# Gated cross-attention block: x read transposed and split on load instead of normalised and turned on TensorE

**Profiler page.** One profiled execution on the slowest core, in us unless ns is written; L12 is line 12 of the kernel. 1 busy time (PEld: TensorE's weight loads), 2 busy tenths in 40 slices (PEclk: granted clock), 3 DMA queues, 4 the chain that ended last, 5 costly groups with the idle time before them and its releaser, 6 DMA issues. The chain is left out here.

```text
span 1360.7 us, 32788 instructions
## 1 busy us (share of the span) xinstructions
PE 1321.2 (97%) x10864; PEld 1117.5 (82%) x10864; DVE 1078.5 (79%) x2889; ACT 863.8 (63%) x2928; POOL 730.2 (54%) x766
## 2 busy tenths in 40 slices
PE   7989899999999999999999999999999999999988
PEld 6887788878888887888888887878888888888867
DVE  5437879798887979798887978888797979889764
ACT  5227485775848586675848586675848577575842
POOL 0103564655656565655656565565656466565641
PEclk9999999999999999999999999999999999999999
DMA  7822102020200202020110302020110202010000
GB/s 263 240 76 66 32 2 78 10 63 24 58 28 13 73 1 63 24 63 24 47 39 0 85 1 63 24 63 24 35 50 1 85 1 63 24 63 23 17 17 31
DMA packets 53074, 66.48 MB, mean 49 GB/s; under 512 B 23024, under 2 KB 29168, under 8 KB 52976
## 3 DMA queue, kind: packets, MB, share of 16 engines
q1 hardware_dynamic: 52976, 65.52, 16.2%
HBM read 40.87 MB, written 24.64 MB: 48 GB/s over the span
## 5 line engine op out<-in xcount | busy, mean ns | idle before, releaser
L796 ACT ACTIVATE probs<-probs,neg_max 128x120 f32<-128x120 f32 x1024 | 390.4, 388 | 27.3 <-DVE neg_max L1064 27.3
L1355 POOL TENSOR_TENSOR probs<-probs,recip 128x960 f32<-128x960 f32 x128 | 229.2, 1791 | 209.3 <-DVE recip L1075 209.3
L1060 DVE SCALAR_TENSOR_TENSOR probs<-mask_in,score_bank 128x120 f32<-128x120 f32 x1024 | 213.8, 271 | 123.1 <-PE score_bank L461 95.3
L402 PE MATMUL rotating<-xnt_or_act,w_query 128*128 128x256 f32 x1536 | 197.3, 285 | 5.3 <-DVE xnt_or_act L1046 5.3
L402 PE MATMUL rotating<-w_gate,mixed_gate 128*128 128x512 f32 x768 | 194.9, 403 | 6.7 <-DVE xs L1086 3.8
L796 ACT ACTIVATION_READ_ACCUMULATOR probs<-probs,neg_max 128x1 f32 x1024 | 197.7, 193 | 0.0
L402 PEld LDWEIGHTS rotating<-xnt_or_act,w_query 128*128 128x128 f32 x1536 | 188.7, 191 | 10.0 <-ACT query_t L788 7.9
L402 PE MATMUL rotating<-w_proj,attn_t 128*128 128x512 f32 x768 | 194.2, 402 | 1.5 <-DVE xnt_or_act L1046 1.5
L402 PE MATMUL rotating<-w_value,xnt_or_act 128*128 128x512 f32 x720 | 178.2, 396 | 0.0
L402 PE MATMUL rotating<-mixed_key,w_key 128*128 128x512 f32 x720 | 174.5, 394 | 0.0
L1064 DVE TENSOR_REDUCE neg_max<-probs 128x4 f32<-128x480 f32 x256 | 167.2, 653 | 8.8
(11 more groups left out here) (129 smaller groups left out, 2255.2 us busy)
## 6 DMA issues: line engine op xcount, KB each, us to landing
xs<-in_x_dram SPq DMA_DIRECT2D x64, 256.0 KB, 2.8
out_dram<-gated SPq DMA_DIRECT2D x64, 256.0 KB, 3.0
value_scratch<-gated SPq DMA_DIRECT2D x16, 240.0 KB, 2.6
mask_in<-in_mask_dram SPq DMA_DIRECT2D x16, 240.0 KB, 2.7
keys_t<-key_scratch SPq DMA_DIRECT2D x16, 240.0 KB, 3.5
values<-value_scratch SPq DMA_DIRECT2D x16, 240.0 KB, 3.8
probs<-in_ctx_t_dram SPq DMA_DIRECT2D x6, 480.0 KB, 7.1
key_scratch<-query_t SPq DMA_DIRECT2D x12, 240.0 KB, 4.9
```

The costliest lines, as they stand in the source:

```text
L402: mm = pe.matmul(bank, stationary(a, c), moving(b, c), start=(i == 0), stop=(i == MATMULS - 1))
L796: e = act.activation(probs[:, t % 2, head, :], probs[:, t % 2, head, :], ACT.Exp, bias=neg_max[:, t % 2, head:head + 1], accum_out=sums[:, ...
L1060: z = dve.scalar_tensor_tensor(out=probs[:, t % 2, head, :], in0=neg_dist[:, t, :], scalar=SLOPES[head], in1=score_banks[j][:, g * NK:(g + ...
L1355: pool.tensor_tensor(part, part, recip[:, t % 2, heads].unsqueeze(2).to_broadcast((P, H // 2, NK)), ALU.mult)\
```

**Starting point.**

| what | value |
| --- | --- |
| time, median of 3 runs | 1359.54 us (1358.67 to 1360.37) |
| the profiled execution | 1362.47 us, of which the span in the trace is 1360.7 us |
| TensorE matmul (PE) busy | 1321.2 us, 97% of the span |
| TensorE weight load (PEld) busy | 1117.5 us, 82% |
| VectorE (DVE) busy | 1078.5 us, 79% |
| ScalarE (ACT) busy | 863.8 us, 63% |
| GpSimd (POOL) busy | 730.2 us, 54% |
| mean granted TensorE clock | 0.995 of full speed |
| HBM traffic | 40.87 MB read, 24.64 MB written, 48 GB/s over the span |
| DMA queue of loads and stores | 16.2% of 16 engines' span |
| GpSimd's rest of a split, 128x512 (`xnt_or_act<-square,xnt_or_act`) | 1292 ns each |
| ScalarE's read of a query bank (`query_t<-rotating`) | 600 ns each |
| VectorE's rest of a turned tile / its normalisation | about 681 / 684 ns each |

**Reference program.**

```python
def _layernorm(x, axis=-1, eps=1e-05):
    m = jnp.mean(x, axis=axis, keepdims=True)
    v = jnp.var(x, axis=axis, keepdims=True)
    return (x - m) / jnp.sqrt(v + eps)

# x (16, 512, 512) float32, ctx (16, 120, 512) float32; 16 heads of 32
# cross-attention: query = _layernorm(x), keys = values = ctx
Q = (query @ W_q.T).reshape(b, q_len, NUM_HEADS, HEAD_DIM).transpose(0, 2, 1, 3)
K = (keys @ W_k.T).reshape(b, k_len, NUM_HEADS, HEAD_DIM).transpose(0, 2, 1, 3)
V = (values @ W_v.T).reshape(b, k_len, NUM_HEADS, HEAD_DIM).transpose(0, 2, 1, 3)
scores = jnp.einsum('bhqd,bhkd->bhqk', Q, K) * scale
dist = (query_pos[:, :, None] - key_pos[:, None, :]).astype(scores.dtype)
scores = scores - _slopes(NUM_HEADS)[None, :, None, None] * dist[:, None, :, :]
scores = jnp.where(mask[:, None, :, :] == 0, -jnp.inf, scores)
m = jnp.max(scores, axis=-1, keepdims=True)
e = jnp.exp(scores - m)
attn = e / (1.0 + jnp.sum(e, axis=-1, keepdims=True))
out = jnp.einsum('bhqk,bhkd->bhqd', attn, V).transpose(0, 2, 1, 3).reshape(b, q_len, DIM) @ W_o.T

# token-mix feed-forward, on _layernorm of its input
x_prev = jnp.concatenate([jnp.zeros((B, 1, C), x.dtype), x[:, :-1, :]], axis=1)
xr = mu_r * x + (1.0 - mu_r) * x_prev
xk = mu_k * x + (1.0 - mu_k) * x_prev
r = jax.nn.sigmoid(xr @ W_r.T)
k_act = jnp.square(jax.nn.relu(xk @ W_k.T))
ffn = r * (k_act @ W_v.T)

x = x + tanh(g_xattn[0]) * attention(_layernorm(x), ctx)
x = x + tanh(g_ffn[0]) * feed_forward(_layernorm(x))
```

**Patch.** The first norm is taken apart. The mean is moved into the query weight: on chip, in the prologue, eight matmuls with a matrix of 1/512 give the column mean of the weight, VectorE subtracts it and the weight is split again. The factor 1/std is moved behind the product: GpSimd makes it, a small store and a broadcast load lay it out as a row over all partitions, and VectorE multiplies it in as it reads a query bank (`query_out`, now on VectorE). x comes a second time from memory already transposed (`x_t`, laid out by the host as the other transposed inputs are), ScalarE and GpSimd split it from SBUF, and the tiles for the statistics come in a third load of x. `normalise1`, `turn1`, `turn1_out` and `turn1_low` are gone; the query product takes 512 tokens at a time. The order of steps on all engines is written anew, banks are given out differently, and the prologue loads x and its statistics between the weights, its loop over context chunks written out.

```diff
...
-    ("turn2", 0, 0), ("gate", 3, -1), ("proj", 2, 0), ("turn1", 1, 1),
-    ("value", 3, -1), ("proj", 3, 0), ("query", 0, 1), ("query", 1, 1), ("query", 2, 1), ("query", 3, 1),
+    ("proj", 0, 0), ("value", 0, -1), ("value", 1, -1), ("proj", 1, 0), ("gate", 2, -1), ("value", 2, -1),
+    ("gate", 3, -1), ("proj", 2, 0), ("value", 3, -1), ("proj", 3, 0),
+    ("query", 0, 1), ("query", 1, 1), ("query", 2, 1), ("query", 3, 1),
 )
...
-SPARE_BANKS = {("turn1", 0): "score_bank0", ("turn2", 1): "score_bank1", ("turn1", 2): "probs_bank",
-               ("turn2", 2): "attn_bank", ("turn1", 3): "attn_bank", ("turn2", 3): "probs_bank"}
-
-
-def flamingo_block(nc, x, ctx_t, qpos, kpos, mask, g_xattn, g_ffn, wq, wk, wv, wo,
+SPARE_BANKS = {("turn2", 0): "score_bank0", ("turn2", 1): "score_bank1", ("turn2", 2): "score_bank2",
+               ("turn2", 3): "probs_bank"}
...
-        norm1 = sb("norm1", [P, 2, D])
+        xt_raw = sb("xt_raw", [P, CT, S])
+        rstd_row = sb("rstd_row", [P, S])
+        x_again = sb("x_again", [P, 2, D])
...
+            def load_xt(b):
+
+                if earlier(b, 0, 1):
+                    sp.wait_ge(xt_low, b * QT)
+                sp.dma_start(xt_raw[:], x_t[bass.ds(b, 1)].rearrange("b (c p) n -> p (b c) n", p=P))\
+                    .then_inc(xt_loaded, 16)
+
+            def store_rstd(b):
+                sp.wait_ge(rstd1_ready, b + 1)
+                sp.dma_start(rstd_scratch[bass.ds(b, 1)].rearrange("b (p t) -> p (b t)", p=P), rstd1[:])\
+                    .then_inc(rstd_stored, 16)
+
+            def load_rstd(b):
+
+                sp.wait_ge(rstd_stored, b * 16 + 16)
+                if earlier(b, 0, 1):
+                    sp.wait_ge(read["query"], b * CT)
+                sp.dma_start(rstd_row[:], rstd_scratch[bass.ds(b, 1)].to_broadcast((P, S)))\
+                    .then_inc(rstd_loaded, 16)
...
+            pe.wait_ge(column_mean_ready, 1)
+            pe.wait_ge(weight_low, 3)
+            for c in range(CT):
+                for part in (HI, LO):
+                    mm = pe.matmul(attn_bank[:], column_mean[:], w_query[:, part, c, :],
+                                   start=(c == 0 and part == HI), stop=(c == CT - 1 and part == LO))
+            mm.then_inc(column_mean_done, 1)
...
-            def turn1(b, t, steps):
-                pe.wait_ge(norm1_ready, b * QT + t + 1)
-                for c in range(CT):
-                    channels = slice(c * P, (c + 1) * P)
-                    mm = pe.transpose(bank_of["turn1", t][:, channels], norm1[:, t % 2, channels], ident[:])
-                return mm
...
-            def query(b, u, steps):
-
-                half, pair = divmod(u, 2)
-
-                pe.wait_ge(read["turn1"], b * QT + (half + 1) * QT // 2)
-                for n in range(2 * steps[0], 2 * steps[-1] + 2):
-                    i, step = divmod(n, MATMULS)
-                    m = pair * 2 + i
-                    mm = product(bank_of["query", u][:, i * S // 2:(i + 1) * S // 2],
-                                 lambda s, c: w_query[:, s, c, m * P:(m + 1) * P],
-                                 lambda s, c: xnt_or_act[:, s, c, half * S // 2:(half + 1) * S // 2], [step])
+            def query(b, m, steps, banks=bank_of):
+                if m == 0 and steps[0] == 0 and not (isinstance(b, int) and b == 0):
+                    pe.wait_ge(xt_low, (b + 1) * QT)
+                for step in steps:
+                    c, part = divmod(step, len(SPLIT_PASSES))
+                    if m == 0 and isinstance(b, int) and b == 0:
+                        if step == 0:
+                            pe.wait_ge(xt_high, QT)
+                        if part == 1:
+                            pe.wait_ge(xt_low, c + 1)
+                    mm = product(banks["query", m][:], lambda s, c: w_query[:, s, c, m * P:(m + 1) * P],
+                                 lambda s, c: xt_or_act[:, s, c, :], [step])
...
+                use("gate", 0, range(9))
                 all_scores(0)
-                use("gate", 0)
+                use("gate", 0, range(9, MATMULS))
...
-                use("turn1", 0)
-                use("gate", 3, range(9, MATMULS))
...
-                use("turn1", 1)
                 use("value", 3)
-                use("turn1", 2)
                 use("proj", 3)
-                use("query", 0)
+                use("turn2", 2)
                 if last:
                     pe.wait_ge(read["value"], b * QT)
                     gate(b, 0, range(MATMULS), tail_bank).then_inc(done["gate"], 1)
-                use("turn2", 2)
-                use("query", 1, range(9))
-                use("turn1", 3)
-                use("query", 1, range(9, MATMULS))
+                use("query", 0)
+                use("query", 1)
                 use("turn2", 3)
                 use("query", 2)
                 use("query", 3)
...
+            def centre_high():
+                act.wait_ge(centred, 1)
+                act.copy(w_query[:, HI], xs[:, 0]).then_inc(centred_high, 1)
...
-            def turn1_out(b, t):
+            keys_out(2, 0, False)
+
+            def split_x_high(b, t):
+                if t == 0 or isinstance(b, int) and b == 0:
+                    act.wait_ge(xt_loaded, b * 16 + 16)
                 if isinstance(b, int) and b == 1:
                     act.wait_ge(late_done, len(LATE_USES))
                 elif earlier(b, 0, 2 * QT):
                     act.wait_ge(done["value"], (b - 2) * QT + t + 1)
-                act.wait_ge(done["turn1"], b * QT + t + 1)
-                act.copy(xnt_or_act[:, HI, :, t * P:(t + 1) * P],
-                         bank_of["turn1", t][:].rearrange("p (c q) -> p c q", c=CT)).then_inc(turn1_high, 1)
-
-            def query_out(b, u):
-                half, pair = divmod(u, 2)
-                act.wait_ge(done["query"], b * 4 + u + 1)
-                act.mul(query_t[:, pair * 2:pair * 2 + 2, half * S // 2:(half + 1) * S // 2],
-                        bank_of["query", u][:].rearrange("p (m q) -> p m q", m=2), SCALE).then_inc(read["query"], 1)
+                act.copy(xt_or_act[:, HI, :, t * P:(t + 1) * P], xt_raw[:, :, t * P:(t + 1) * P]).then_inc(xt_high, 1)
...
             def statistics1(b, t):
-                dve.wait_ge(x_loaded[t], b * 16 + 16)
+                dve.wait_ge(again_loaded[t % 2], (b * 2 + t // 2) * 16 + 16)
                 if earlier(b, 0, 1):
                     dve.wait_ge(stats1_ready, (b - 1) * QT + t + 1)
-                    dve.wait_ge(norm1_ready, (b - 1) * QT + t + 1)
+                    dve.wait_ge(var1_ready, b)
                 apart(dve)
-                dve.bn_stats(stats1[:, t, :], x_tile(b, t)).then_inc(stats1_part, 1)
+                dve.bn_stats(stats1[:, t, :], x_again[:, t % 2]).then_inc(stats1_part, 1)
                 dve.wait_ge(stats1_part, b * QT + t + 1)
                 apart(dve)
                 dve.bn_aggr(mv1[:, t, :], stats1[:, t, :]).then_inc(stats1_ready, 1)
-            def normalise1(b, t):
-                dve.wait_ge(rstd1_ready, b * QT + t + 1)
-                if earlier(b, t, 2):
-                    dve.wait_ge(done["turn1"], b * QT + t - 1)
-                dve.tensor_scalar(norm1[:, t % 2], x_tile(b, t), mv1[:, t, 0:1], rstd1[:, t:t + 1], ALU.subtract, ALU.mult)\
-                    .then_inc(norm1_ready, 1)
-
-            def turn1_low(b, t):
-                dve.wait_ge(turn1_high, b * QT + t + 1)
-                part = xnt_or_act[:, :, :, t * P:(t + 1) * P]
-                dve.tensor_tensor(part[:, LO], bank_of["turn1", t][:].rearrange("p (c q) -> p c q", c=CT),
-                                  as_f32(part[:, HI]), ALU.subtract).then_inc(read["turn1"], 1)
+            def query_out(b, m, banks=bank_of):
+                dve.wait_ge(done["query"], b * CT + m + 1)
+                if m == 0:
+                    dve.wait_ge(rstd_loaded, b * 16 + 16)
+                by_tile = lambda ap: ap.rearrange("a (t p) -> a t p", t=QT)
+                dve.scalar_tensor_tensor(out=by_tile(query_t[:, m, :]), in0=by_tile(banks["query", m][:]), scalar=SCALE,
+                                         in1=rstd_row[:].rearrange("a (p t) -> a t p", t=QT),
+                                         op0=ALU.mult, op1=ALU.mult).then_inc(read["query"], 1)
...
-                after((distances_from_queries, None))
-                if last:
-                    normalise2(b, 2)
-                    residual(b, 3)
-                    statistics2(b, 3)
-                    mix_key(b, 1)
-                    mix_gate(b, 1)
-                else:
-                    mix_key(b, 1)
-                    residual(b, 3)
-                    normalise2(b, 2)
-                    statistics2(b, 3)
-                    after((statistics1, 3))
-                    mix_gate(b, 1)
-                    after((normalise1, 3), (turn1_low, 2))
+                residual(b, 3)
+                statistics2(b, 3)
+                after((distances_to_keys, None), (query_out, 0))
```

(186 more changed lines are left out.)

271 lines of the change are left out of this document (140 added, 131 removed).

**Outcome.** New time over old: 0.9777, so faster.

The changed kernel takes 1329.20 us (1328.74 to 1330.07, 4 runs) against 1359.86 us (1358.67 to 1360.37) on the same chip: 30.7 us less, ratio 0.9777 with a 95% interval of 0.976 to 0.9793.

A forecast was written before the change was run, and what follows sets the result against it. TensorE was taken to bound the kernel: 1359.5 - 39.3 (transposes) - 5 (query product) + 2 (column mean) + 2 (prologue waits) - 2 (first batch's saved wait) = about 1317 us, range 1304 to 1332.

The forecast's parts named there:

- 39.3 us for the transposes: First norm on TensorE: its transposes go, 10.4 + 9.7 + 9.6 + 9.6 = 39.3 us less, all in stretches without slack.
- The query product: TensorE's query matmuls, 512 columns instead of 256: 197.3 us today, estimated 0 to 11 us less, counted as 5.
- The column mean: Prologue on TensorE: eight added matmuls for the query weight's column mean, 8 x 0.24 = 2 us more.
- The waits around the prologue: Prologue: 2 us of added waits, against about 2 us saved where the first batch no longer waits for turned tiles.
- Waits in the loop: TensorE waiting each turn for query reads and 1/std: above 2.8 us in 15 turns eats the gain; slower, chance 0.03.

**Why the direction and the cause were right and the size too large.**

**The main cause.** The kernel became 30.7 us faster because TensorE, 97% busy before and after, no longer does the 256 transposes of the first norm. Put back alone, 16 in each of 15 turns of the loop, without a step for any other engine, they took the changed kernel from 1329.2 to 1358.3 us: 29.1 us, 95% of the gain. They stood in blocks of four inside the query products and turned a constant; the places of the old ones were others.

**The step that was mis-sized: 39.3 us for the transposes.** The forecast of 1317 us (1304 to 1332) took their price from the busy time of their four group rows, where the profile sums up like instructions. The 29.1 us measured for 240 make 31 us for 256, so 8 of the 12 us by which the forecast was too low come from this term. Rows of short blocks over-count: a block of four transposes lasts 0.60 us in the timeline, but the next product starts 0.35 us after it, since the end of one lies over the beginning of the other. A block of six product matmuls lasts 1.63 us with the next start 1.48 us on, so that a short block loses more of its length by it. In the run with the transposes back, their row said 35.9 us while TensorE's total rose by 28.3 us. The trace before held the warning: its matmul groups by form add up to 1437.5 us, the engine's total is 1321.2. The Trainium skill, TensorE: Matmul & The Clock Gate, section "Step-by-step: what each phase is for", says that the drain of one matmul overlaps the fill of the next; this trace agrees, with a block that lasts 0.60 us and the next one 0.35 us behind its start. The Trainium skill, Perfetto Trace Analysis, section "Identifying the Most-Contended Engine", says that matmul busy time is not a good measure of how close a kernel is to its roofline, because pipelined matmuls look smaller in the trace. Here the engine's total followed the time (28.3 against 29.1 us), and the row of one group looked larger than its cost by 23% (35.9 against 29.1 us).

**The query product: counted 5 us, measured 5.8.** With the product of 15 batches cut back into halves of 256 tokens alone the changed kernel took 1334.95 us; by the ratios to the kernel before, measured beside each, the difference is 4.4 us. The term was right, and by some luck: the 5 was the middle of an estimate of 0 to 11 us, and the rows themselves (197.3 against 183.4 us) would have said 14.

**The column mean: 2 us of matmuls, as counted** (2.0 us). The waits around the prologue were counted as even, and nearly are, though in larger pieces: the first scores come 3.4 us earlier, the first batch takes 2.3 us longer. In the stretch from 130 to 150 us of that batch TensorE was busy for 14.07 us at a granted clock of 0.83, before for 17.00 us at 0.95. It stood there for 1.34, 1.37 and 2.50 us one after the other; from 140.5 to 147.4 us its granted clock was 0.51, which is the lower level, 1.2 GHz, and the 12 matmuls of an output projection lasted 5.13 us in place of 2.95 to 3.03 in the loop.

**Waits in the loop: put at nothing in the sum, though the forecast named them as the way to a slower kernel.** The query reads on VectorE do wait for 1/std to come back from memory: the store landed 2.9 us after its issue and the load arrived at 688.65 us in the trace, 1.0 us after VectorE was free; the last turn of the second norm then came 0.46 us late on TensorE, in 7 of 14 turns. Making 1/std earlier on GpSimd took these waits away and made the turns 74.8 us long in place of 74.7 or 75.4; the whole stayed at 1329.5 us, as batch 0 lost 1.8 us. A second wait, 0.5 us in each turn before the output projection of tile 1, belongs to the new order: it went when VectorE took that tile first, but came back as 0.70 us before the turn of the second norm, with 1329.2 us in all. With both moves the kernel took 1328.2 us. By the traces the pace there is set by a relay: ScalarE's exponentials, then its attention tile, then ten microseconds of VectorE's list with hardly a gap. With VectorE's list ahead of the relay shortened by 0.87 us the wait shrank by 0.07 us. That ScalarE is the one to change fits this, but no run shows it. Nor did one take away the 0.86 us for which GpSimd holds up a VectorE pass inside those ten microseconds.

**What is left of the 12 us.** With 31 in place of 39.3 the forecast's sum is about 1325 us, 4 us under the measured time. The stages say where they lie. The loop, at 1.94 us a turn for the transposes and 0.46 us for the query product, each measured alone, should have become 2.40 us a turn shorter and became 2.01 us shorter, so the new lists give back 0.39 us a turn, 5.5 us in all. Making 1/std earlier won 0.30 of it (turns of 74.80 in place of 75.09 us on average). The waits named above come to 10.2 us in the loop, where the old lists had 8.6 us for the turned tiles and the residual. The first batch, too, became 2.3 us longer where the same prices would have made it 2.6 us shorter, so it gives back about 5. Against that the stretch before it wins some 3 us beyond its own transposes and the column mean, and the tail 3.3 us, of which 1.5 differ between executions with the same last batch.

**What to carry to other kernels.**

On an engine that fills the span, work taken away comes back as time nearly one to one, but price it by the distance from start to start of its blocks in the timeline, and hold the sum of the group rows against the engine's total first: where they differ, the short blocks are the ones priced too high. The distances are no exact price either: they said 24 to 27 us for the transposes, where 29.1 were measured, and 11 us for the halved query product, where 5.8 were; the rows said 37 and 13. A wait of half a microsecond is a gain only if the engine that ends it has slack behind it; follow its list back to what it waits for itself before moving a step. When a step that frees a small buffer moves back, the load into that buffer moves with it: here the kernel with 0.9 us of statistics moved back, and two moves that had cost nothing, took 23 us more than the changed one.

**What the runs showed of the hardware that was not expected.**

VectorE's last pass of a feed-forward tile (two inputs from SBUF, 128x512) takes 0.75 us alone and up to 1.8 us. In the changed kernel one started at 580.04 us, while GpSimd scaled probabilities from 579.17 to 580.96, and took 1.46 us. With the pass for the attention tile put before it (and 1/std made earlier) it started at 582.97, after GpSimd's had ended at 582.66, and took 0.75. The lines of the changed kernel, then those of the other:

```profile
579.17 1.79 POOL L1410 TENSOR_TENSOR probs<-probs,recip 128x960 f32<-128x960 f32 x1 [1.56 <-DVE recip L1121]
```

```profile
579.14 0.69 DVE L1181 SCALAR_TENSOR_TENSOR gated<-gated,rotating 128x512 f32<-128x512 f32 x1
580.04 1.46 DVE L1184 SCALAR_TENSOR_TENSOR gated<-gated,half_gate,xs 128x512 f32<-128x512 f32 x1 [0.22 <-DVE gated L1181]
```

```profile
580.87 1.79 POOL L1410 TENSOR_TENSOR probs<-probs,recip 128x960 f32<-128x960 f32 x1 [1.56 <-DVE recip L1121]
```

```profile
582.97 0.75 DVE L1184 SCALAR_TENSOR_TENSOR gated<-gated,half_gate,xs 128x512 f32<-128x512 f32 x1 [0.22 <-DVE gated L1181]
```

The pass just before it, at 579.14, has one input in PSUM and took 0.69 us beside the same GpSimd pass. All 64 of these passes in the changed kernel's trace fall in with this: in 43 of them a GpSimd pass of two SBUF inputs had more than 0.3 us to go, and the VectorE pass ended 0.545 to 0.550 us after it; in the others it had at most 0.21 us to go, or none ran, and the pass took 0.75 to 0.76 us. The Trainium skill, SBUF — State Buffer, section "SBUF: two separate sides", says that of a VectorE instruction with two SBUF inputs and a GpSimd instruction that reads SBUF the one that starts first holds a shared port pair and the other is blocked. The trace agrees, in the other order too: GpSimd's difference of the feed-forward input (`diff<-xn2t`) takes 1.55 to 1.56 us in the 14 places where it starts during that VectorE pass, and 1.03 to 1.23 in the 18 others.

The query read on VectorE, with its rearranged row of 1/std, took 1.07 us where the residual on the same shape takes 0.75. Whether the rearrangement is the reason is not shown.
